# Conv 2 of a spline graph network: the fifth knot without a weight

## The diff under test

The weights of the five knots add up to 1, so the fifth knot's weight can be replaced by 1 less the other four. In conv 2, Z holds four knots only (256 columns for a tile, two chunks each instead of five for two tiles). The fifth knot's operand is the plain source row, and that already lies turned, with the same ReLU, in `ehT` (for the end's root product). The four other knots' matrices are made less the fifth's, once, ahead of conv 2. So that one chunk of `ehT` holds the source rows of two tiles, `sum_ends` now writes all source rows before all target rows, and `base_out` reads accordingly. `turn_ends` stands one group earlier in TensorE's order, behind the second product pair, and ScalarE's copy of it moves with it.

```diff
--- before.py
+++ after.py
@@ -335,6 +335,7 @@
         s_wc = sem("weights_centred")
         s_rst = sem("restarts_written")
         s_zero, s_m0 = sem("T1_zeroed"), sem("M2_first_row_zeroed")
+        s_unit = sem("W2_knots_less_the_last")
         s_iota, s_cm = sem("row_numbers_made"), sem("centring_made")
 
         pool_gate, pe_gate, sp_gate = sem("pool_gate"), sem("pe_gate"), sem("sp_gate")
@@ -782,7 +783,7 @@
 
                         wait(act, s["turn"], g, f"t{j}")
 
-                        first, chunks = (0, 2) if j % 2 == 0 else (2, 3)
+                        first, chunks = (0, 2) if j % 2 == 0 else (2, 3 if n == 1 else 2)
                         act.activation(ZT[j // 2][:, first:first + chunks, :], bank[j % 2][:, 0:chunks * P], ACT.Relu)\
                             .then_inc(s["zt"].sem, 1)
 
@@ -798,9 +799,6 @@
                         act.activation(srow[e.slot(SLOTS)][:, :, C], back_tiles_of(rowI, e), ACT.Copy)\
                             .then_inc(s["rowid"].sem, 1)
                     if n == 2 and g.within(G):
-                        wait(act, s["et"], g)
-                        wait(act, s["er"], g - 1)
-                        act.activation(ehT[:, :], bank[6][:, :], ACT.Relu).then_inc(s["ets"].sem, 1)
                         wait_fill(act, s["nload"], g, 16)
                         wait(act, s["npe"], g - 1, "nt")
                         act.activation(nh[:, :, :], nt[g.parity][:, :, 0:C], ACT.Copy).then_inc(s["xn"].sem, 1)
@@ -832,6 +830,11 @@
                         act.activation(jst[:, 4, :], jst[:, 2, :], ACT.Sqrt).then_inc(s["root"].sem, 1)
                     if (g + 1).within(G):
                         evacuate(g + 1, 0)
+                        if n == 2:
+                            wait(act, s["et"], g + 1)
+                            wait(act, s["er"], g)
+                            wait(act, s["prod"], g, "m3")
+                            act.activation(ehT[:, :], bank[6][:, :], ACT.Relu).then_inc(s["ets"].sem, 1)
                         evacuate(g + 1, 1)
                     if (g - 1).within(G):
                         e = g - 1
@@ -1012,21 +1015,31 @@
 
                 def product_pair(g, q):
 
-                    def part(r, chunk, weights, rows, start, stop):
-                        return pe.matmul(bank[2 + r][:, 0:KO], ZT[q][rows, chunk, :],
+                    def part(r, stationary, weights, rows, start, stop):
+                        return pe.matmul(bank[2 + r][:, 0:KO], stationary[rows],
                                          Wk[n - 1][rows, weights].rearrange("p k o -> p (k o)"), start=start, stop=stop)
 
                     whole, low, high = slice(0, P), slice(0, C), slice(C, P)
+                    if n == 1:
+                        knots_0, shared, knots_1 = (0, 1), ZT[q][:, 2, :], (3, 4)
+                    else:
+                        knots_0, shared, knots_1 = (0, 1), ehT[:, q * P:q * P + P], (2, 3)
                     wait(pe, s["zt"], g, f"zt{2 * q}")
                     wait(pe, s["comb"], g - 1 if q == 0 else g, "v2" if q == 0 else "v0")
-                    part(0, 0, 0, whole, True, False)
-                    part(0, 1, 1, whole, False, False)
-                    wait(pe, s["zt"], g, f"zt{2 * q + 1}")
+                    for k in (0, 1):
+                        part(0, ZT[q][:, knots_0[k], :], k, whole, k == 0, False)
+                    if n == 1:
+                        wait(pe, s["zt"], g, f"zt{2 * q + 1}")
+                    else:
+                        wait(pe, s["ets"], g)
                     wait(pe, s["comb"], g - 1 if q == 0 else g, "v3" if q == 0 else "v1")
-                    part(0, 2, 2, low, False, True).then_inc(s["prod"].sem, 1)
-                    part(1, 2, 2, high, True, False)
-                    part(1, 3, 0, whole, False, False)
-                    part(1, 4, 1, whole, False, True).then_inc(s["prod"].sem, 1)
+                    part(0, shared, 2, low, False, True).then_inc(s["prod"].sem, 1)
+                    part(1, shared, 2, high, True, False)
+                    if n == 2:
+                        wait(pe, s["zt"], g, f"zt{2 * q + 1}")
+                    for k in (0, 1):
+                        mm = part(1, ZT[q][:, knots_1[k], :], k, whole, False, k == 1)
+                    mm.then_inc(s["prod"].sem, 1)
 
                 def turn_messages(e):
                     wait(pe, s["comb"], e, "msg")
@@ -1088,8 +1101,6 @@
                 def step(g):
                     if g.within(G):
                         product_pair(g, 0)
-                        if n == 2:
-                            turn_ends(g)
                         turn_z(g, 2)
                     if (g - 1).within(G):
                         turn_messages(g - 1)
@@ -1103,6 +1114,8 @@
                     if g.within(G):
                         product_pair(g, 1)
                     if (g + 1).within(G):
+                        if n == 2:
+                            turn_ends(g + 1)
                         turn_z(g + 1, 1)
                     if g.within(G):
                         node_roots(g)
@@ -1119,6 +1132,7 @@
             for name in ("comb", "row", "out"):
                 end_of(pe, cs[1][name])
             end_of(pe, m2["norm"], LAST_PASS[0][1])
+            pe.wait_ge(s_unit, 1)
             conv(2)
             last_pass(*LAST_PASS[1])
             for name in ("comb", "row", "out"):
@@ -1376,13 +1390,14 @@
                     wait_fill(dve, s["gathered"], g, 32 * TPG)
                     wait(dve, s["et"], g - 2)
                     wait(dve, s["z"], g - 2, "z3")
-                    rows = gath[g.slot(SLOTS)].rearrange("p t e c -> p (t e) c")
-                    V_.tensor_tensor((lnc, lnq)[g.parity][:, :, :], rows[:, :, 0:C], rows[:, :, U:U + C], ALU.add)\
+                    rows = gath[g.slot(SLOTS)].rearrange("p t e c -> p e t c")
+                    V_.tensor_tensor((lnc, lnq)[g.parity].rearrange("p (e t) c -> p e t c", e=2),
+                                     rows[:, :, :, 0:C], rows[:, :, :, U:U + C], ALU.add)\
                         .then_inc(s["h"].sem, 1)
 
                 def spread_z(g, j):
 
-                    knots_of = slice(0, K) if j % 2 == 0 else slice(K - 1, KR)
+                    knots_of = slice(0, K - 1) if n == 2 else slice(0, K) if j % 2 == 0 else slice(K - 1, KR)
                     if n == 1:
                         wait(dve, s["a0r"], g)
                         w = a0r[:, j, knots_of]
@@ -1394,11 +1409,12 @@
                         i = g.parity * TPG + j
                         row = lnc[:, i:i + 1, :]
                     else:
-                        row = (lnc, lnq)[g.parity][:, 2 * j:2 * j + 1, :]
-                    at_ = j % 2 * KO
-                    V_.tensor_tensor(Z[g.parity][:, j // 2, at_:at_ + KO].rearrange("p (k c) -> p k c", c=C),
-                                     row.broadcast_to([P, K, C]),
-                                     w.unsqueeze(2).broadcast_to([P, K, C]), ALU.mult).then_inc(s["z"].sem, 1)
+                        row = (lnc, lnq)[g.parity][:, j:j + 1, :]
+                    k_ = K if n == 1 else K - 1
+                    at_ = j % 2 * k_ * C
+                    V_.tensor_tensor(Z[g.parity][:, j // 2, at_:at_ + k_ * C].rearrange("p (k c) -> p k c", c=C),
+                                     row.broadcast_to([P, k_, C]),
+                                     w.unsqueeze(2).broadcast_to([P, k_, C]), ALU.mult).then_inc(s["z"].sem, 1)
 
                 def scan(g):
 
@@ -1463,10 +1479,11 @@
                 def base_out(g):
                     wait(dve, s["er"], g)
                     wait_fill(dve, s["bstore"], g - 2, 16)
-                    r = bank[7][:, :].rearrange("p (t c) -> p t c", c=C)
+                    r = bank[7][:, :].rearrange("p (e t c) -> p e t c", e=2, c=C)
                     o = be[g.parity].rearrange("p t (e c) -> p (t e) c", c=C)
-                    rows = gath[g.slot(SLOTS)].rearrange("p t e c -> p (t e) c")
-                    V_.tensor_tensor(o, r, rows[:, :, 2 * U:2 * U + C], ALU.add).then_inc(s["base"].sem, 1)
+                    rows = gath[g.slot(SLOTS)].rearrange("p t e c -> p e t c")
+                    V_.tensor_tensor(be[g.parity].rearrange("p t (e c) -> p e t c", c=C), r,
+                                     rows[:, :, :, 2 * U:2 * U + C], ALU.add).then_inc(s["base"].sem, 1)
                     wait(dve, s["base"], g, "acc")
                     V_.tensor_tensor(o, o, bias[1][:, :].unsqueeze(1).broadcast_to([P, NPP, C]), ALU.add)\
                         .then_inc(s["base"].sem, 1)
@@ -1580,6 +1597,9 @@
             end_of(dve, cs[1]["comb"])
             end_of(dve, cs[1]["at"])
             last_pass(*LAST_PASS[0])
+            last_knot = Wk[1][:, KC - 1:KC].rearrange("p a k o -> p a (k o)").broadcast_to([P, KC - 1, KO])
+            pairs_of_knots = Wk[1][:, 0:KC - 1].rearrange("p a k o -> p a (k o)")
```

(1 more changed line is left out.)

## The computation

```python
def spline_conv(x, edge_index, pseudo, W, root, bias):      # W: (25, 64, 64), K = 5
    src, dst = (edge_index[0], edge_index[1])
    xk = jnp.einsum('ni,kio->nko', x, W)
    v = pseudo * (K - 1)
    bot = jnp.floor(v)
    frac = v - bot
    ...
    for s0 in (0, 1):
        for s1 in (0, 1):
            b0 = frac[:, 0] if s0 else 1.0 - frac[:, 0]
            b1 = frac[:, 1] if s1 else 1.0 - frac[:, 1]
            idx = jnp.clip(bot[:, 0] + s0, 0, K - 1) + K * jnp.clip(bot[:, 1] + s1, 0, K - 1)
            msg = msg + (b0 * b1)[:, None] * xk[src, idx]
    agg = jax.ops.segment_max(msg, dst, num_segments=N)
    ...
    return agg + x @ root + bias
...
h = jax.nn.relu(spline_conv(x, edge_index, edge_attr, W1, root1, bias1))
out = spline_conv(h, edge_index, edge_attr, W2, root2, bias2)
```

## The kernel as it stood

| | |
|---|---|
| time, median of 3 | 1779.49 us (1778.5 to 1780.92) |
| the profiled execution: its time, its span | 1780.99 us, 1779.2 us |
| mean granted clock of TensorE | 0.966 |
| busy share of the span: PE, DVE, ACT, POOL | 84%, 79%, 42%, 69% |
| L1016 product matmuls, both convs | 2352 of 464 ns, 655.2 us |
| L1009 turns of Z, both convs | 980 of 274 ns, 171.7 us |

### Its profile

The page is one execution under the profiler, slowest core; times in us unless marked ns, Lnnn a source line. Parts: engine busy times, 40 slices in busy tenths (PEclk is TensorE's granted clock), DMA queues, the critical chain, the costliest instruction groups (busy, mean ns, idle before and its releaser), DMA issues.

```text
span 1779.2 us, 33700 instructions
## 1 busy us (share of the span) xinstructions
PE 1496.6 (84%) x7834; PEld 998.7 (56%) x7834; DVE 1399.6 (79%) x2704; ACT 742.8 (42%) x1840; POOL 1231.8 (69%) x1207
## 2 busy tenths in 40 slices
PE   3978888888888888999999999996776767776774
PEld 2856566666666655777777777774343333343432
DVE  6259999999999966888888888885676666666674
ACT  3533333333333353333333333335555555555453
POOL 5026777777777747777777777742577777777776
PEclk9989999999999988999999999998999999999898
DMA  8974444444444435877777788763333332323330
GB/s 140 165 106 103 106 102 102 104 107 103 102 103 106 102 77 152 212 208 209 208 204 203 203 205 205 203 180 91 75 70 76 73 69 69 69 68 69 69 75 19
DMA packets 451934, 218.45 MB, mean 123 GB/s; under 512 B 306089, under 2 KB 432058, under 8 KB 451896
## 3 DMA queue, kind: packets, MB, share of 16 engines
q1 hardware_dynamic: 355584, 138.37, 30.7%
q0 software_dynamic: 44864, 65.52, 17.6%
q10 hardware_dynamic: 51448, 14.14, 6.0%
HBM read 128.08 MB, written 92.64 MB: 124 GB/s over the span
## 4 chain that ended last, share of the span: by engine, by line
PE 33%; POOL 12%; issue 8%; DMA 4%; ACT 4%; DVE 3%; POOLq 0%; DVEq 0%; ACTq 0%; SPq 0%
PE bank L1016 18%; POOL gath L610 6%; POOL out_dram L617 5%; PE bank L1009 3%; DMA gath<-M,gidx 3%; PE bank L1058 2%; PE bank L1075 2%; PE bank L1140 2%; PE bank L1047 1%; PE bank L1036 1%; PE bank L1067 1%; PE bank L1084 1%; DVE arena L1630 1%; PE bank L1159 1%; DMA arena<-T 1%
## 5 line engine op out<-in xcount | busy, mean ns | idle before, releaser
L1016 PE MATMUL bank<-Wk,arena 128*128 128x320 f32 (+1 forms) x2352 | 655.2, 464 | 56.2 <-ACT arena L786 56.2
L1016 PEld LDWEIGHTS bank<-Wk,arena 128*128 128x128 f32 (+1 forms) x2352 | 326.9, 188 | 302.3 <-issue 224.3
L610 POOL DMA_INDIRECT gath<-T,gidx x392 | 394.5, 1006 | 131.6 <-issue 125.3
L786 ACT ACTIVATE arena<-bank 128x256 f32<-128x256 f32 (+1 forms) x392 | 168.9, 433 | 310.7 <-PE bank L1009 310.7
L610 POOL DMA_INDIRECT gath<-in_x_dram,gidx x196 | 197.9, 1010 | 138.2 <-ACT gidx L706 79.4
L610 POOL DMA_INDIRECT gath<-M,gidx x196 | 211.1, 1077 | 117.8 <-issue 55.2
L617 POOL DMA_INDIRECT T<-srow,sidx x196 | 213.5, 1089 | 79.3 <-issue 63.7
L1419 DVE TENSOR_TENSOR arena<-bank,A 128x320 f32<-128x320 f32 x392 | 191.6, 489 | 84.2 <-PE bank L1016 80.1
L617 POOL DMA_INDIRECT out_dram<-srow,sidx x196 | 199.0, 1016 | 61.3 <-issue 60.4
L1009 PE MATMUL bank<-ident,arena 128*128 128x128 f32 x980 | 171.7, 274 | 13.1 <-DVE arena L1399 13.0
L1009 PEld LDWEIGHTS bank<-ident,arena 128*128 128x128 f32 x980 | 124.1, 141 | 44.4 <-issue 12.6
(11 more groups left out here) (212 smaller groups left out, 2665.8 us busy)
## 6 DMA issues: line engine op xcount, KB each, us to landing
T<-arena SPq DMA_DIRECT2D x96, 272.0 KB
arena<-T SPq DMA_DIRECT2D x48, 544.0 KB
T<-zero ACTq DMA_DIRECT2D x1, 13281.2 KB, 97.6
B<-arena SPq DMA_DIRECT2D x49, 256.0 KB
arena<-B SPq DMA_DIRECT2D x49, 256.0 KB, 3.7
arena<-in_x_dram SPq DMA_DIRECT2D x48, 256.0 KB, 4.0
out_dram<-arena SPq DMA_DIRECT2D x48, 256.0 KB, 3.3
begins_cut<-begins_d SPq DMA_DIRECT2D x49, 128.5 KB, 3.4
```

Source lines behind the costliest of these rows:

```text
L610: pool.indirect_dma_start(out=gath[slot][:, j, k, 0:width], out_offset=None, in_=table, in_offset=bass.IndirectOffsetOnAxis(gidx[slot][:, ...
L786: act.activation(ZT[j // 2][:, first:first + chunks, :], bank[j % 2][:, 0:chunks * P], ACT.Relu)\
L1016: return pe.matmul(bank[2 + r][:, 0:KO], ZT[q][rows, chunk, :], Wk[n - 1][rows, weights].rearrange("p k o -> p (k o)"), start=start, stop= ...
```

## Measured

The kernel needs nearly the same time, 0.43% less.

The changed kernel takes 1771.79 us (median of 6 runs, 1769.62 to 1773.58); the kernel before 1778.99 us in the same comparison (6 runs). The ratio is 0.9957, 95% interval 0.9944 to 0.9970: faster by 0.43%, 7.2 us. The profiled execution has a span of 1771.0 us, against 1779.2 us.

A forecast was written before the change was run, and what follows sets the result against it. TensorE's queue was taken to bound conv 2, with a period of 10.96 us. 1779.5 us less 10.8 us for 49 groups, plus a little at the start, gave 1769.0 us; range 1766.3 to 1773.2.

The forecast's parts named there:

- a little at the start: Start of conv 2: a small unsized loss added after subtracting the groups' 10.8 us, giving 1769.0 us.
- The term for the groups: Conv 2, TensorE: two fewer turns of Z save 0.22 us per group, 10.8 us over 49 groups.
- only changes places: Conv 2, TensorE: the turn of the ends (0.44 us) moves within the queue and its length stays.
- VectorE's and ScalarE's savings give nothing of their own: Conv 2: spreads cut from 320 to 256 columns and a shorter ScalarE copy are off the path, gaining nothing.
- The copy of the ends is covered: Conv 2: ScalarE's 0.60 us copy should be hidden behind the turn of z1, node roots and turn back.
- The rival, a stall in every group: Conv 2: TensorE waits 0.60 us per group for ScalarE's copy, ending about 1798 us; chance of slower 0.03.
- That GpSimd can do a group of eight gathers in about 10.3 us: Conv 2: GpSimd's possible pace is below the new 10.74 us period, so it is not the next limit.
- The subtraction of the matrices: Ahead of conv 2: it touches 640 columns once and takes under 1 us.

The follow-up runs named there:

- the move alone: The kernel before with only the new row order and the later turn and copy of the ends, still five knots and ten chunks: 1779.54 us, ratio 1.0001.

## Review

### Why the prediction was right, and where it missed

**The main cause.** Conv 2 is bound by TensorE's queue, and the change takes two turns of 128 columns, 0.11 us each, out of every group. The period fell from 10.96 to 10.74 us, as forecast, with TensorE busy for 100 of 100 us at the full clock in both kernels. When one such turn was put back for each pair of tiles, and nothing else, the period was 10.96 us again and the time 1779.75 us, against 1778.64 us of the kernel before in the same comparison (ratio 1.0007, interval 0.9997 to 1.0016): the whole gain was gone.

**The sum was mis-sized, though within the range.** The forecast was 1769.0 us: 1779.5 us, less 10.8 us for two turns in each of 49 groups, plus "a little at the start", 0.3 us. Measured were 1771.79 us, 7.2 us below the kernel before (1778.99 us in the same comparison). The term for the groups came out; the term for the start was too small, and with it failed the step that the turn of the ends "only changes places". What the traces show:

- The steady groups gave a little more than forecast: 0.245 us each over 46 groups, 11.3 us. That it was more is luck, not foresight: the kernel before lost 0.12 us in every fourth group ahead of the root product of the ends; with the turn of the ends moved one group ahead this is gone, also in the kernel with the move alone (all periods 10.95 or 10.96 us).
- The start of conv 2 cost 1.33 us. This was not foreseen. Group 1 waits for gathered rows in both kernels, so nothing that TensorE saves ahead of that wait counts. And the moved turn of the ends had filled part of that wait: TensorE now idled 2.00 us in place of 1.08, its granted clock fell to 0.5, and the next twelve product matmuls took 4.85 in place of 3.25 us. With turns of the identity put into the gap they took 3.25 us, and the kernel 1769.31 us. The Trainium skill, page "TensorE: Matmul & The Clock Gate", Part 1, says that the throttled state is the default and activity releases it; the trace agrees, with 0.50 behind the gap and 1.00 again from 689 us, after steady work.
- The rest, from the end of conv 2, was 1.6 us longer in the profiled execution of the changed kernel. Its code is the same there, and in the six kernels profiled here this part lasts 548.0 to 550.9 us without following the change. So this looks like scatter, from one trace of each kernel; its cause stays open.

Conv 2 as a whole became 9.75 us shorter (556.06 to 546.31 us between VectorE's first sum and GpSimd's first gather for the attention layer). The medians, 7.2 us apart and by the ratio's interval 5.3 to 10.0 us, are compatible with this; how much of the remaining 2.5 us is chance is open.

**"VectorE's and ScalarE's savings give nothing of their own": right.** A spread went from 485 to 420 ns. With all spreads of conv 2 put back to 320 columns the period stayed 10.74 us and the time was 1769.54 us (ratio to the kernel before 0.9952, interval 0.9936 to 0.9969). ScalarE's shorter copies were not put back by themselves; but with them and the shorter spreads in place, two turns on TensorE took the whole gain away.

**"The copy of the ends is covered": right.** The turn of z1, the node roots and the turn back stand between, 0.22 + 0.89 + 0.39 = 1.5 us for a copy of 0.60 us, and TensorE shows no wait for it. The rival, a stall in every group that ends at 1798 us, did not come.

**That GpSimd can do a group of eight gathers in about 10.3 us, and so is not the next limit: right, though read from one window of 78 gathers beside one of 73.** The kernel before started its first gather of conv 2 at 661.89 us and its 161st at 868.52 us: 206.63 us for 20 groups, 10.33 us each, with VectorE at 86 to 87%. GpSimd's windows of that kernel (stretch, us, busy us with its gathers, TensorE's clock, DMA share, GB/s):

```profile
700.00:800.00 100.00, 76.57 (x77) 1.00 0.80 212
800.00:900.00 100.00, 76.19 (x78) 1.00 0.79 208
```

and one of the kernel with a turn put back for each pair of tiles:

```profile
1000.00:1100.00 100.00, 77.76 (x74) 1.00 0.78 204
```

Later GpSimd keeps TensorE's pace. From the 81st gather to the 353rd a group takes 10.74 us in the changed kernel, and 10.96 us with the turns put back, although GpSimd's own work is the same in both. So the 10.74 us are not its limit. GpSimd shows no wait longer than 0.3 us there; its gathers take longer instead (1037 ns on average from 800 to 1100 us in the changed kernel, 1008 ns in the kernel before), and what lengthens them is not shown. In the changed kernel neither TensorE nor VectorE waited for a gather from 697 to 1200 us. The lead is not large, though: with TensorE's gap at the start filled, one group waited for its rows and lasted 11.42 us.

**The subtraction of the matrices: right.** It took 0.82 us at 669.85 us, in a stretch where VectorE waited for gathered rows until 673.80 us, and cost nothing.

### What to carry to other kernels

Where one engine's pieces fill the chain of waits end to end, an instruction taken out of its queue is worth its own length in every round, and shorter work of the others is worth nothing. Add the start and the end of the stage to the sum apart: ahead of a wait for data nothing is gained, and an instruction that is moved away from such a wait can leave a gap that TensorE pays for with its clock. Look also for rounds that are not as long as the others; here every fourth one was 0.12 us longer, and the move that the change needed happened to remove it.

### What the runs showed of the hardware

A gap of about 2 us was enough to lower TensorE's clock here. Ahead of group 1's first turn, behind a few microseconds of work at the full clock:

| kernel | idle us | clock 685 to 689 us | the twelve matmuls, us |
|---|---|---|---|
| before | 1.08 | 1.00 | 3.25 |
| changed | 2.00 | 0.57 | 4.85 |
| one turn per pair put back | 1.97 | 0.63 | 4.89 |
| the move alone | 1.90 | 0.61 | 4.89 |
| spreads as long as before | 0.65 | 1.00 | 3.25 |
| gap filled | 0.27 | 1.00 | 3.25 |

Each row is one profiled execution. The three with 1.9 us or more fell to the low level, the three with 1.1 us or less did not. The end of conv 2 has one more gap of this kind: with the move alone TensorE idled 2.18 us there and the next twelve matmuls took 4.81 us; in the changed kernel it idled 1.81 us, and with one turn per pair put back 1.83 us, the clock stayed at 1.00, and they took 3.25 and 3.26 us. That every fourth group was longer in the kernel before goes with the loop, which holds four groups a round; that its turn-around on ScalarE is the cause was only argued.
